# Output weights of a Mamba block staged through six buffers in place of two

**Profile.** How to read it: one execution, slowest core, us unless ns; L and a number is a source line. 1 busy time by engine, 2 the same in 40 slices (tenths; PEclk the granted TensorE clock), 3 DMA queues, 4 the chain that set the end, 5 groups by cost and what they waited for, 6 DMA issues and landing times. The chain is left out here.

```text
span 5020.8 us, 70457 instructions
## 1 busy us (share of the span) xinstructions
PE 4565.0 (91%) x22732; PEld 3513.1 (70%) x22732; DVE 4026.6 (80%) x3218; ACT 2699.3 (54%) x4809; POOL 3212.0 (64%) x1444
## 2 busy tenths in 40 slices
PE   8968887999999999999999999987775999998999
PEld 3436665777777777777777777766563888887998
DVE  6868887999999999999999999999995333334554
ACT  3446665776777677677767767765553111111111
POOL 1147777999999899999989989999992000000000
PEclk9978898999999999999999999998887999998999
DMA  8963446335533633543453363364335555552221
GB/s 272 321 260 125 145 146 232 129 140 175 202 133 133 237 141 132 203 161 141 155 200 141 141 225 134 138 221 150 130 135 156 154 143 141 142 150 94 80 81 70
DMA packets 376904, 804.50 MB, mean 160 GB/s; under 512 B 63307, under 2 KB 205291, under 8 KB 355724
## 3 DMA queue, kind: packets, MB, share of 16 engines
q1 hardware_dynamic: 367564, 769.40, 44.7%
q0 software_dynamic: 4608, 16.78, 1.0%
q10 hardware_dynamic: 4608, 16.78, 0.8%
HBM read 583.16 MB, written 219.69 MB: 160 GB/s over the span
## 5 line engine op out<-in xcount | busy, mean ns | idle before, releaser
L818 POOL TENSOR_TENSOR ssm_db<-ssm_du,ssm_b_all 128x1024 f32<-128x1024 f32 x1024 | 2427.1, 2405 | 41.8 <-POOL ssm_du L832 19.4
L1167 DVE TENSOR_TENSOR_SCAN ssm_da<-ssm_da,ssm_db 128x1024 f32<-128x1024 f32 x768 | 1753.6, 2283 | 38.1 <-ACT ssm_da L1020 30.9
L864 PE MATMUL ssm_p_in<-ssm_xln,ssm_w 128*128 128x512 f32 x5712 | 1517.0, 419 | 106.5 <-ACT ssm_u_new L1044 77.8
L864 PEld LDWEIGHTS ssm_p_in<-ssm_xln,ssm_w 128*128 128x128 f32 x5712 | 1098.3, 196 | 402.5 <-issue 66.1
L1020 ACT ACTIVATE ssm_da<-ssm_delta,ssm_par 128x511 f32<-128x511 f32 x2048 | 1328.4, 680 | 0.0
L883 PE MATMUL ssm_p_y<-ssm_ident,ssm_h 128*128 128x128 f32 x8192 | 1066.1, 282 | 121.7 <-POOL ssm_h L825 114.2
L883 PEld LDWEIGHTS ssm_p_y<-ssm_ident,ssm_h 128*128 128x128 f32 x8192 | 971.0, 146 | 280.3 <-POOL ssm_h L825 163.9
L1177 DVE TENSOR_TENSOR ssm_h<-ssm_da,ssm_c_all 128x1024 f32<-128x1024 f32 x768 | 939.8, 1224 | 61.8 <-PE ssm_p_y L883 27.2
L825 POOL TENSOR_TENSOR ssm_h<-ssm_h,ssm_c_all 128x1024 f32<-128x1024 f32 x256 | 607.5, 2373 | 269.1 <-DVE ssm_h L1167 269.1
L1316 PE MATMUL out_p_o<-out_wo_hl,out_y_hl 128*128 128x512 f32 x3072 | 709.3, 393 | 46.0 <-DVE out_wo_hl L1387 36.0
L1316 PEld LDWEIGHTS out_p_o<-out_wo_hl,out_y_hl 128*128 128x128 f32 x3072 | 581.5, 190 | 174.2 <-issue 32.7
(11 more groups left out here) (148 smaller groups left out, 3423.6 us busy)
## 6 DMA issues: line engine op xcount, KB each, us to landing
ssm_w<-w_scratch SPq DMA_DIRECT2D x112, 2048.0 KB, 8.1
ssm_xln<-xln_scratch SPq DMA_DIRECT2D x72, 512.0 KB, 6.7
xln_scratch<-emb_xhl SPq DMA_DIRECT2D x32, 1024.0 KB, 5.5
ssm_u<-u_scratch SPq DMA_DIRECT2D x128, 256.0 KB, 2.9
ssm_b_all<-bc_scratch SPq DMA_DIRECT2D x64, 512.0 KB, 7.6
ssm_c_all<-bc_scratch SPq DMA_DIRECT2D x64, 512.0 KB, 10.4
ssm_taps<-in_taps SPq DMA_DIRECT2D x128, 256.0 KB, 8.3
w_scratch<-ssm_w SPq DMA_DIRECT2D x16, 2048.0 KB, 7.5
```

The lines of the kernel that those rows point to most:

```text
L818: pool.tensor_tensor(db[:, j % DR], du[:, s:s + 1, :].to_broadcast([P, G, L]), b_all[:, G * j:G * j + G, :], ALU.mult).then_inc(db_ok, 1)
L864: mm = pe.matmul(bank[:].rearrange("p (t n) -> p t n", t=TT), w[:, s, a, at:at + P], xln[:, :, c, k, :], start=(k == 0 and n_ == 0), stop= ...
L1167: dve.tensor_tensor_scan(at.rearrange("p n l -> p (n l)"), da[:, j % 2].rearrange("p n l -> p (n l)"), db[:, j % DR].rearrange("p n l -> p ...
```

**Timings so far.**

| | before |
|---|---|
| median of three runs | 5020.2 us (5015.48 to 5027.07) |
| the profiled execution: its own time | 5022.68 us |
| its span | 5020.8 us, 70457 instructions |
| its granted TensorE clock, mean | 0.957 |
| PE busy | 4565.0 us (91%) |
| DVE busy | 4026.6 us (80%) |
| ACT busy | 2699.3 us (54%) |
| POOL busy | 3212.0 us (64%) |
| first transfer of `out_phase` issued | 3814.26 us from the span's start |
| 16 slices of the weights issued | 3816.2 to 3870.5 us |
| first and second tile's matmuls start | 3831.58 and 3888.55 us |
| PE idle in `out_phase` before the matmuls | 46.0 us, 36.0 of them until the subtraction of a weight slice |

**Reference program.**

```python
h = token_embedding(x)                       # gathered rows, plus a correction for 64 ids
h = h + mamba(layernorm(h))                  # 8 sequences of 512 tokens, H = 1024, D = 2048
h = h + routed_ffn(layernorm(h))

# the end of mamba():
y = y_scan + u * D_param
y = y * silu(gate)                           # [512, 2048] per sequence
return y @ W_out.T                           # W_out [1024, 2048]
```

**Modification.**

`out_phase` stages the weights through six places of 128 x 1024: the two of `wo`, the two halves of the second tile's y buffer (`y[:, 1]`), and the buffers of the residual (`h0`) and of the sum (`h1`). Slice k is now loaded when the low part of slice k - 6 has been made. There is a load semaphore for each place, so six instead of two. SyncE waits for the low part of all 16 slices before it issues the loads of g, y and the residual that come behind them. To free semaphores, the VectorE steps of the embedding phase that had semaphores of their own (`stats_ok`, `rstd_ok`, `diff_ok`) count on `chain`, and the feed-forward phase's reciprocal counts on `std_ok`; `mask` is moved up in the text.

```diff
--- before.py
+++ after.py
@@ -1,3 +1,4 @@
+import itertools
 from contextlib import ExitStack
 
 import concourse.bass as bass
@@ -145,16 +146,13 @@
         gathered = m.sems("gathered", TT)
         tab_mm = m.sem("tab_mm")
         h0_ok = m.sem("h0_ok")
-        stats_ok = m.sem("stats_ok")
         mv_ok = m.sem("mv_ok")
         std_ok = m.sem("std_ok")
-        rstd_ok = m.sem("rstd_ok")
         xln_ok = m.sem("xln_ok")
         tr_mm = m.sem("tr_mm")
         hi_ok = m.sem("hi_ok")
         xf_ok = m.sem("xf_ok")
         lo_ok = m.sem("lo_ok")
-        diff_ok = m.sem("diff_ok")
         h0_st = m.sems("h0_st", 2)
         x_st = m.sems("x_st", 2)
         wx_ld = m.sem("wx_ld")
@@ -394,6 +392,17 @@
             dve.tensor_scalar(row_of[:], row_f[:], 0.0, float(VOCAB - 1), ALU.max, ALU.min).then_inc(chain, 1)
             dve.wait_ge(chain, 4)
 
+            links = itertools.count(10)
+
+            def mask(i):
+                s, link = i % 2, next(links)
+                if i >= 2:
+                    dve.wait_ge(tab_mm, i - 1)
+                dve.tensor_tensor(diff[:, s], ids_row[:, P * i:P * i + P],
+                                  id_col[:, 0:1].to_broadcast([N_IDS, P]), ALU.bitwise_xor).then_inc(chain, 1)
+                dve.wait_ge(chain, link)
+                dve.tensor_scalar(hit[:, s], diff[:, s], 0, None, ALU.is_equal).then_inc(hit_ok, 1)
+
             def find_row(i):
                 dve.tensor_copy(row[:, i % TT], row_of[:, i:i + 1]).then_inc(row_ok, 1)
 
@@ -414,15 +423,6 @@
             dve.wait_ge(table_ok, 2)
             dve.tensor_scalar(table[:], p_tab[0:N_IDS, :], first[:, 1:2], None, ALU.mult).then_inc(table_ok, 1)
 
-            def mask(i):
-                s = i % 2
-                if i >= 2:
-                    dve.wait_ge(tab_mm, i - 1)
-                dve.tensor_tensor(diff[:, s], ids_row[:, P * i:P * i + P],
-                                  id_col[:, 0:1].to_broadcast([N_IDS, P]), ALU.bitwise_xor).then_inc(diff_ok, 1)
-                dve.wait_ge(diff_ok, i + 1)
-                dve.tensor_scalar(hit[:, s], diff[:, s], 0, None, ALU.is_equal).then_inc(hit_ok, 1)
-
             def token(i):
                 s = i % 2
                 dve.wait_ge(gathered[i % TT], 16 * (i // TT + 1))
@@ -433,15 +433,17 @@
                 dve.tensor_tensor(h0[:, s], gather[:, i % TT], p_tab[:, :], ALU.add).then_inc(h0_ok, 1)
                 dve.wait_ge(h0_ok, i + 1)
                 for c in range(2):
-                    dve.bn_stats(stat[:, s, 6 * c:6 * c + 6], h0[:, s, 512 * c:512 * c + 512]).then_inc(stats_ok, 1)
-                dve.wait_ge(stats_ok, 2 * i + 2)
+                    link = next(links)
+                    dve.bn_stats(stat[:, s, 6 * c:6 * c + 6], h0[:, s, 512 * c:512 * c + 512]).then_inc(chain, 1)
+                dve.wait_ge(chain, link)
                 dve.bn_aggr(mv[:, s], stat[:, s]).then_inc(mv_ok, 1)
 
             def norm(i):
                 s = i % 2
                 dve.wait_ge(std_ok, i + 1)
-                dve.reciprocal(rstd[:, s], std[:, s]).then_inc(rstd_ok, 1)
-                dve.wait_ge(rstd_ok, i + 1)
+                link = next(links)
+                dve.reciprocal(rstd[:, s], std[:, s]).then_inc(chain, 1)
+                dve.wait_ge(chain, link)
                 dve.tensor_scalar(xln[:, s], h0[:, s], mv[:, s, 0:1], rstd[:, s, 0:1],
                                   ALU.subtract, ALU.mult).then_inc(xln_ok, 1)
 
@@ -1246,11 +1248,15 @@
         h0 = m.sb("h0", [P, H])
         h1 = m.sb("h1", [P, H])
         ys = (y_hl, y_hl2)
+
+        y1 = y[:, 1].rearrange("p k n -> p (k n)")
+        stage = (wo[:, 0], wo[:, 1], y1[:, 0:H], y1[:, H:], h0[:], h1[:])
+        NS = len(stage)
         p_o = [m.ps(f"p_o{i}", [P, H]) for i in range(2)]
         bstat = m.sb("bstat", [P, 12])
         mv = m.sb("mv", [P, 2])
 
-        wo_ld = m.sems("wo_ld", 2)
+        wo_ld = m.sems("wo_ld", 6)
         whi_ok = m.sem("whi_ok")
         wlo_ok = m.sem("wlo_ok")
         y_ld = m.sems("y_ld", 2)
@@ -1293,9 +1299,10 @@
 
             load(0, 0)
             for k in range(DT):
-                if k >= 2:
-                    sp.wait_ge(wlo_ok, k - 1)
-                sp.dma_start(wo[:, k % 2], io["wo"][:, k, :]).then_inc(wo_ld[k % 2], 16)
+                if k >= NS:
+                    sp.wait_ge(wlo_ok, k - NS + 1)
+                sp.dma_start(stage[k % NS], io["wo"][:, k, :]).then_inc(wo_ld[k % NS], 16)
+            sp.wait_ge(wlo_ok, DT)
             run_tiles(sp, tile)
             sp.wait_ge(h1_st, 16 * (BATCH * TT + 1))
 
@@ -1340,8 +1347,8 @@
 
             high(0, 0, 0)
             for k in range(DT):
-                act.wait_ge(wo_ld[k % 2], 16 * (k // 2 + 1))
-                nc.scalar.copy(wo_hl[:, 0, k, :], wo[:, k % 2]).then_inc(whi_ok, 1)
+                act.wait_ge(wo_ld[k % NS], 16 * (k // NS + 1))
+                nc.scalar.copy(wo_hl[:, 0, k, :], stage[k % NS]).then_inc(whi_ok, 1)
             with act.Fori(0, BATCH - 1) as b:
                 tiles(b)
             tiles(BATCH - 1, last=True)
@@ -1384,7 +1391,7 @@
             low(0, 0, 0)
             for k in range(DT):
                 dve.wait_ge(whi_ok, k + 1)
-                dve.tensor_tensor(wo_hl[:, 1, k, :], wo[:, k % 2], wo_hl[:, 0, k, :], ALU.subtract).then_inc(wlo_ok, 1)
+                dve.tensor_tensor(wo_hl[:, 1, k, :], stage[k % NS], wo_hl[:, 0, k, :], ALU.subtract).then_inc(wlo_ok, 1)
             with dve.Fori(0, BATCH - 1) as b:
                 tiles(b)
             tiles(BATCH - 1, last=True)
@@ -1650,8 +1656,8 @@
                 dve.tensor_tensor(lo, src, hi, ALU.subtract).then_inc(wlo_ok, 1)
 
             dve.wait_ge(std_ok, 1)
-            dve.reciprocal(rstd[:], std[:]).then_inc(rstd_ok, 1)
-            dve.wait_ge(rstd_ok, 1)
+            dve.reciprocal(rstd[:], std[:]).then_inc(std_ok, 1)
+            dve.wait_ge(std_ok, 2)
 
             def norm(b, v, begin=False):
                 i = TT * b + v
```

**Predicted.** With six buffers the transfers bound the stage at 1.83 us a slice: slices end 21 us earlier, g's 5.6 us lead is lost, TensorE resumes 15.7 us earlier and the shift reaches the end: 5004 us, range 4997 to 5011.

**Effect.** New time over old: 0.9956, so close to no change.

The changed kernel takes 4999.87 us (median of five runs, 4990.55 to 5004.28), the kernel before 5021.08 us in the same comparison. The ratio is 0.9956 with a 95% interval of 0.9941 to 0.997: 21 us less, between 15 and 30. The profiled execution took 4999.87 us.

A forecast was written before the change was run, and what follows sets the result against it.

The forecast's parts named there:

- The end of the slices: Output projection, first tile: the sixteenth slice's subtraction was to end near 3855.5 us, 21 us earlier.
- the second tile's load: Output projection: g, issued 5.6 us ahead of the last subtraction's end before, would wait for it; 17.3 us to TensorE stay.
- What bounded the stage: Start of the output projection: the round of load, cast and subtraction with two buffers, 2.9 us a slice, not an engine.
- The rate of the transfers: Weight slice loads: 192 GB/s at a share of 0.67 taken as 287 GB/s in full use, 1.83 us a slice.
- The transfers as the one bound: Six buffers: transfers at 1.83 us a slice bound the stage, against VectorE's 1.2 us and TensorE's 1.45 us.
- The part given back: Second tile's g, issued 5.6 us ahead of the last subtraction's end before, now waits for that end.
- TensorE's second start: Second tile of the output projection: TensorE resumes at 3872.8 us, 15.7 us earlier, its gap growing from 10 to about 15 us.
- the 17.3 us from g's issue to TensorE: Second tile: the chain of load, product, cast and subtraction from g's issue to TensorE's next run stays at 17.3 us.
- The strongest way to no change: Output projection: four extra loads delay the first y, transfers run no faster, subtractions end at 3871 or later; 5020 us, chance 0.12.

**Why the prediction held, and where its sum was off.**

The prediction said 5004 us (4997 to 5011), faster. Measured were 4999.87 us, 0.9956 of the kernel before, with an interval of 0.9941 to 0.997. Direction and range held. The end of the slices and the second tile's load were both put too late, together by 5.8 us, and the 7 us of room in the range took that up.

**What bounded the stage, and the main cause of the gain: right.** With two staging buffers a slice of the output weights was loaded only after the slice two before it had been split, so TensorE's first tile waited for a round of load, cast and subtraction; it was busy 32 of 64 us (3816 to 3880 us). With six buffers the 16 slices are split 36.4 us after the phase's first load instead of 62.6 us, and TensorE starts the second tile after 52.75 us instead of 74.3. From there to the end of the span pass 1131.8 us against 1132.3 us before, so the 21.5 us reach the end, and they account for the 21 us measured. With the two buffers put back and only the merged semaphores of the change left, the kernel took 0.9995 of the time before (0.9985 to 1.0005), 1 us less: the gain is the staging's. With four buffers, none of them y's, the slices ended after 42.5 us, TensorE resumed after 54.1 us, and the kernel took 0.9963 (0.995 to 0.9975), which can't be told from six.

**The rate of the transfers: mis-sized.** The prediction took 192 GB/s at a DMA share of 0.67 for 287 GB/s in full use and so 1.83 us a slice, which put the last subtraction at 41.2 us after the first load. It came at 36.4 us. The step that failed is the scaling by the share of busy DMA engines. That g and y were in the window isn't the reason. These are windows of the kernel before, the first with the first two slices queued behind y, the second with slices alone going round two buffers (stretch, length, busy PE, PEld, DVE, ACT, POOL; granted clock, DMA share, GB/s):

```profile
3823.00:3825.00 2.00, 0.00 (x0) 0.00 (x0) 1.25 (x1) 0.00 (x0) 0.00 (x0) 0.50 1.02 402
3826.00:3870.00 44.00, 27.43 (x78) 18.39 (x78) 18.82 (x16) 16.35 (x15) 0.00 (x0) 0.74 0.51 147
```

Slices alone, 147 GB/s at a share of 0.51, would be scaled to 288 GB/s, the prediction's figure again; queued, they ran at 402 GB/s in the same trace. Going round two buffers, 1.3 slices were under way in the mean (an estimate: 3.8 us to landing, one slice every 2.9 us), and the share at which DMA engines counted as busy then overstates how much of their full rate was used. In the changed kernel, where slices queue, they ran at 399 to 416 GB/s (the first six) and at 382 GB/s in the mean of the other ten, so 1.27 to 1.37 us a slice. The Trainium skill's page "DMA: Bandwidth & Descriptors", section "Bandwidth", gives 341 GB/s for a transfer of 1 MB and 425 GB/s for one of 16 MB, measured on a single core. This trace agrees in kind: 0.52 MB slices came to 399 to 416 GB/s when they were queued behind each other, and to 147 GB/s in the mean when they went round two buffers.

**The transfers as the one bound: only half right.** At 1.27 to 1.37 us a slice they stand beside VectorE, which needs 1.14 us (2.27 us from one pair of subtractions to the next where nothing holds it up), and they rested for some 2 us while all six buffers were full. With half of each slice's load left out the slices ended 2.4 us sooner, with half of each subtraction left out 1.3 us sooner, which is within the 1.5 us by which two executions of the same work differed. Both are nearly full, so taking one away wins little. An estimate shows that the rate alone would not have mended the sum: sixteen times 1.37 us in place of 1.83 us gives an end of the slices at 33.8 us (9.5 us until the first y has landed, 21.9 us of transfers, 2.4 us for cast and subtraction), 2.6 us too early. And the slowest of the three on a slice is TensorE: its 96 matmuls of the first tile took 23.39 us in one piece, 1.46 us a slice. After its first start it never waited for a slice; what still held the second tile back was the load of g and y, which waits for the last subtraction.

**The part given back: right in kind.** Since y's buffer and the residual's stage weights, the second tile's g waits for the last subtraction. The prediction said 5.6 us. From the last subtraction's end to TensorE's next run it was 11.7 us before and is 16.3 us now, so 4.6 us. With two buffers, the wait alone moved TensorE's second start by 3.6 us, less than the 5.3 us by which g went out later. The prediction kept the 17.3 us from g's issue to TensorE and said that it might be a little less; they became 16.0 us. In the four kernels in which no slice was under way by then, two buffers or six, it was 15.9 to 16.0 us, and in the four in which slices still were, 17.3 to 18.9 us. With g and y issued 5.9 us earlier, in a kernel that went on with five buffers after its eighth slice and left y free, TensorE resumed 3.0 us sooner in its one trace, and the kernel took the same 0.9956 (0.9941 to 0.997).

**TensorE's second start.** Foreseen was 15.7 us earlier and a gap of about 15 us; it was 21.5 us earlier and the gap was 12.1 us. Of the 5.8 us of difference, 4.8 us are the earlier end of the slices and 1.4 us the shorter load; the 0.35 us by which g went out behind the last subtraction took that much back.

**The strongest way to no change did not happen.** It was that four more loads would delay the first y and run no faster. The first product (y times the gate) came 9.43 us after the first load against 9.50 us, with six slices queued behind y instead of two.

What stays open: a kernel with six buffers that leave y free all the way (four of them in the second tile's split input) was expected to have TensorE resume after about 44 us, and gave no result. So it isn't known what of the late load's price can be had back with six full buffers. Loading the second tile's y ahead of the slices, which four buffers would allow, wasn't tried either.

**What to carry to other kernels.**

When a stage goes round a small ring of buffers (load, convert, free), read the round from the trace and divide by the number of buffers; take the result as a lower bound, since a load lands later the more of them are under way (four buffers gave 42.5 us where the division said 39). Add buffers only until the slowest engine or the transfers are full: here the third and fourth brought TensorE's second start 20 us forward, and the fifth and sixth, which cost the early load of y, 1.4 us. Buffers that lie idle at that time can lend the room, but look at what will be loaded into them next: here TensorE's next start came 4.6 us later behind the last subtraction, which the gain could bear. Take a transfer's rate in full use from a stretch in which several of that kind are queued and the DMA share is near 1 (402 GB/s here, already in the trace of the kernel before), and don't scale the rate of a half-busy stretch by its share (288 GB/s). Compare the idle time and the busy time: here an engine off the critical path was busy 9 us longer for the same matmuls, and no time was lost by that.

**What the runs showed of the hardware.**

- A queue of 0.52 MB transfers with rows of 4 KB ran at 399 to 416 GB/s into one core at its best, and at 382 GB/s in the mean of a longer stretch. The Trainium skill's page "DMA: Bandwidth & Descriptors", section "Bandwidth", says that for transfers from HBM into SBUF the memory's side, about 358 GB/s a core, is the limit, and ties that figure to both cores of a pair streaming; it puts the fabric's limit at 435 GB/s. Here one core ran alone, and both measured rates are above the first figure and below the second; for a core alone the measurement decides.
- The share of busy DMA engines didn't measure the rate: at a share of 0.51 slices moved at 147 GB/s and at 1.02 at 402 GB/s, both in the kernel before.
- The landing time of a slice in the two buffers `wo` grew with what was under way: 3.8 us in the median with two places (3.4 in the kernel with merged semaphores alone), 4.7 with four, 6.4 with six. A latency taken at low depth is too short for a deeper ring.
- TensorE's granted clock was lower in some stretches in which it worked in pieces. A window of the kernel before, where it ran in pieces between the slices, busy 4.58 of 7 us:

```profile
3842.00:3849.00 7.00, 4.58 (x12) 2.87 (x12) 2.62 (x3) 2.37 (x3) 0.00 (x0) 0.72 0.61 194
```

  The mean clock of 0.72 is a mix of the two levels, 0.5 (1.2 GHz) and 1.0 (2.4 GHz). In the changed kernel the same window, 3842 to 3849 us, has TensorE busy for all of its 7 us at 1.00. The pieces alone don't settle it: over the whole first tile the kernel before had 0.82 (3831 to 3879 us), and with the same two buffers and pieces it was 0.89 with the merged semaphores alone (3827 to 3873.5 us) and 0.93 with SyncE's wait for all 16 slices as well (3828 to 3876 us). In the kernel before, TensorE stood idle ahead of each piece until the subtraction of its slice, and the slices don't wait for TensorE, so no time is put down to the clock here.
- Eight profiled executions reached this phase between 3807.8 and 3815.8 us, though the phases before it have the same work and order in all of them. A spread of 8 us hides effects of 3 us in the total time; the trace of the stage can show them, within the 1.5 us by which the stage itself differed between two executions.
